# One transposing DMA for both tiles of a set of queries or keys, and other lots for the loop's tasks

**Profiler page.** The page is one execution under the profiler, slowest core; times in us unless marked ns, Lnnn a source line. Parts: engine busy times, 40 slices in busy tenths (PEclk is TensorE's granted clock), DMA queues, the critical chain, the costliest instruction groups (busy, mean ns, idle before and its releaser), DMA issues.

```text
span 163.4 us, 3665 instructions; the slowest of 8 cores (161.0 to 163.4 us)
## 1 busy us (share of the span) xinstructions
PE 124.2 (76%) x1374; PEld 63.0 (39%) x1374; DVE 90.8 (56%) x296; ACT 103.3 (63%) x125; POOL 67.7 (41%) x154
## 2 busy tenths in 40 slices
PE   7993489585798059879998798798999898869500
PEld 7982144323433024334443332334434643334300
DVE  6659859876147601476587856535456239522440
ACT  3154576447599324969998774675899399968000
POOL 7777656643235832466934894020323023300000
PEclk9999556759999955999999999999999999999965
DMA  5797000332310142112231224320110200110100
GB/s 130 207 280 255 28 6 0 72 72 52 72 27 4 32 80 48 25 23 54 48 76 24 49 52 88 72 52 0 26 28 0 48 4 4 24 26 6 32 0 20
DMA packets 23433, 8.78 MB, mean 54 GB/s; under 512 B 20141, under 2 KB 22957, under 8 KB 23406
## 3 DMA queue, kind: packets, MB, share of 16 engines
q1 hardware_dynamic: 23118, 8.29, 21.5%
q10 hardware_dynamic: 288, 0.16, 0.6%
HBM read 3.67 MB, written 0.13 MB: 23 GB/s over the span
## 4 chain that ended last, share of the span: by engine, by line
PE 32%; issue 18%; DVE 17%; POOL 14%; DMA 7%; SPq 4%; ACT 3%; POOLq 1%; DVEq 0%; ACTq 0%
PE f_pq L2458 25%; PE f_sc L2458 6%; SPq L1816 4%; DMA f_q_oth<-f_s_q 3%; POOL f_qn L2307 3%; DMA f_k_oth<-f_s_k 3%; POOL f_s_q L1762 3%; POOL f_s_q L1764 3%; ACT f_e_sb L2438 3%; DVE f_qko L1911 2%; DVE f_vo L1913 2%; DMA f_q_later<-f_s_q 2%; DVE f_x_sb L2140 1%; POOL f_qko L2328 1%; POOL f_sqo L2294 1%
## 5 line engine op out<-in xcount | busy, mean ns | idle before, releaser
L2438 ACT ACTIVATE f_e_sb<-f_sc 128x1536 f32<-128x1536 f32 (+1 forms) x63 | 88.3, 1441 | 31.9 <-PE f_sc L2458 31.7
L2458 PE MATMUL f_pq<-f_e_sb,f_vo 128*18 128x256 f32 (+3 forms) x560 | 39.7, 393 | 0.4 <-ACT f_e_sb L2438 0.2
L2458 PE MATMUL f_sc<-f_q_oth,f_k_oth 32*128 32x256 f16 x280 | 20.7, 275 | 10.6 <-DMA f_q_later<-f_s_q 6.4
L2022 DVE RECIPROCAL f_rden<-f_pq 128x20 f32<-128x20 f32 (+1 forms) x20 | 5.5, 274 | 31.7 <-PE f_pq L2458 31.6
L2458 PEld LDWEIGHTS f_pq<-f_e_sb,f_vo 128*18 128x18 f32 (+3 forms) x560 | 13.1, 102 | 15.5 <-issue 9.1
L2458 PE MATMUL f_pq<-f_late_s,f_o_t 128*128 128x170 f32 (+3 forms) x80 | 15.9, 324 | 2.0 <-DVE f_o_t L2008 1.9
L2458 PEld LDWEIGHTS f_sc<-f_q_oth,f_k_oth 32*128 32x128 f16 x280 | 7.4, 93 | 24.6 <-issue 15.0
L2458 PEld LDWEIGHTS f_pq<-f_late_s,f_o_t 128*128 128x128 f32 x80 | 11.8, 203 | 11.2 <-issue 9.3
L2458 PE MATMUL f_pq<-f_e_sb,f_v 128*9 128x256 f32 (+2 forms) x192 | 15.2, 443 | 0.6 <-DVE f_res L2026 0.6
L2328 POOL TENSOR_TENSOR f_qko<-f_qko,f_reso 128x160 f32<-128x160 f32 x7 | 3.7, 524 | 27.0 <-DVE f_reso L2026 27.0
L2008 DVE COPY f_o_t<-f_pq 128x256 f32<-128x256 f32 x20 | 8.4, 422 | 7.3 <-PE f_pq L2458 7.1
(11 more groups left out here) (198 smaller groups left out, 184.7 us busy)
## 6 DMA issues: line engine op xcount, KB each, us to landing
f_late_s<-in_late SPq DMA_DIRECT2D x1, 1017.0 KB, 12.0
f_x_sb<-in_x SPq DMA_DIRECT2D x1, 512.0 KB, 9.5
f_xt<-in_x_t SPq DMA_DIRECT2D x1, 512.0 KB, 11.0
f_q_oth<-f_s_q SPq DMA_TRANSPOSE x28, 2.4
f_x_sb<-in_x SPq DMA_DIRECT2D x2, 128.0 KB, 5.5
f_x_sb<-in_x SPq DMA_DIRECT2D x1, 256.0 KB, 6.1
f_xt<-in_x_t SPq DMA_DIRECT2D x1, 256.0 KB, 6.4
f_k_oth<-f_s_k SPq DMA_TRANSPOSE x14, 2.4
```

What stands on the lines that cost most here:

```text
L2022: steps.done(dve.reciprocal(over, wide[:, :, :, w - 1]))
L2438: act.activation(e_sb[:, i % LOTS, 0:n, :], sc[:, bank:bank + n, :], ACT.Exp, scale=1.0 / (Q_SCALE * K_SCALE)).then_inc(exp_done, 1)
L2458: return pe.matmul(out_, l, r, start=start, stop=stop)
```

**Old kernel.**

| what | before |
|---|---|
| time, median of 3 runs | 169.05 us (166.05 to 171.05) |
| profiled execution, its own time | 165.42 us |
| its span on the slowest core | 163.4 us (other cores from 161.0) |
| mean granted TensorE clock, by core | 0.886 to 0.907 |
| PE busy | 124.2 us, 76% of the span |
| ACT busy | 103.3 us, 63%, of which exponentials 88.3 us |
| DVE busy | 90.8 us, 56% |
| POOL busy | 67.7 us, 41% |
| transposing DMAs | 32 for queries, 14 for keys |

**Computes.**

```python
# x: (8, 256, 128) f32, 16 heads of 8; every LN has its own weights
xn = layernorm(x)
q, kk, v = _ln(xn, lna) @ Wq.T + bq, _ln(xn, lnb) @ Wk.T, _ln(xn, lnb) @ Wv.T + bv
def step(carry, i):                      # three rounds
    qp, kp, vp = qcur @ lq_w.T + lq_b, k_full @ lk_w.T + lk_b, v_full @ lv_w.T + lv_b   # 8x8 by head
    sq, sk = _ln(qp, lnc_w) * tscale, _ln(kp, lnd_w)
    scores = einsum('bhqd,bhkd->bhqk', sq, sk) / sqrt(8)
    out = einsum('bhqk,bhkd->bhqd', softmax(scores), vp)
    diff = mean(abs(out - prev))         # over all batches and heads: decides on stopping and window
    qcur = qcur + out
s = attn_out @ Wo.T + bo
g = silu(ffn(xn))                        # ffn: one of 64 weight columns a block, by argmax of a small net
return x + s * g
```

**Change tried.** The places of a tile of keys or queries of the other batches become 12 (`PH`) where 10 are used, so that a tile fills three blocks of 128 columns and both tiles lie in a row. One DMA transposes the 6 (own batch: 8) blocks of a set, where two DMAs transposed 3 (4) each. The turned tiles are stored with the tile index outside the group index, and PE's operands are views with a further dimension. The splitting is done by `split_slots`, which leaves the two unused places out. The semaphores count 16 a set instead of 32. Apart from that, the lag with which the scaled queries of an update are made goes from 6 lots to 3 (`NORMS_AT`), the projections of batches 5, 6 and 7 move from lots 19, 26, 28 to 21, 25, 29, and the feed-forward tasks move by one to three lots.

```diff
--- before.py
+++ after.py
@@ -97,6 +97,7 @@
 SETW = 3
 LOTS = 6
 GQ, GO = H // 4, 3
+PH = 4 * GO
 
 Q_SCALE, K_SCALE = 1024.0, 256.0
 SPREAD_MAX = 80.0
@@ -152,8 +153,8 @@
 
 
 TURN_AT = {n: UNIT_SET[n] + 1 for n in range(len(O_UNITS))}
-PROJECT_AT = {2: 1, 3: 3, 4: 12, 5: 19, 6: 26, 7: 28}
-OWN_AT = {('r', 0): 4, ('x', 0): 31, ('lr', 0): 32, ('lg', 0): 34, ('lg', 1): 35, ('f', 0): 37, ('h', 0): 38, ('f', 1): 39, ('h', 1): 40, ('f', 2): 41, ('h', 2): 45, ('f', 3): 46, ('h', 3): 48, ('rs', 0): 49}
+PROJECT_AT = {2: 1, 3: 3, 4: 12, 5: 21, 6: 25, 7: 29}
+OWN_AT = {('r', 0): 7, ('x', 0): 32, ('lr', 0): 33, ('lg', 0): 34, ('lg', 1): 35, ('f', 0): 38, ('h', 0): 39, ('f', 1): 40, ('h', 1): 41, ('f', 2): 46, ('h', 2): 48, ('f', 3): 49, ('h', 3): 50, ('rs', 0): 52}
 LAST_R1 = max(n for n, (s, u) in enumerate(O_UNITS) if STEPS[s][0] == 1)
 LAST_OWN = max(n for n, (s, u) in enumerate(O_UNITS) if STEPS[s][0] == 2)
 OWN_AT["d", 0] = TURN_AT[LAST_R1] + 1
@@ -212,7 +213,7 @@
 SUMS_AT, SUMMED = ordered(1, 2)
 GUESSES_AT, GUESSED = ordered(2, 3)
 REFINES_AT, REFINED = ordered(2, 3)
-NORMS_AT, NORMED = ordered(3, 6)
+NORMS_AT, NORMED = ordered(3, 3)
 QUERIES = NORMED
 assert sorted(QUERIES + [(0, 0)]) == sorted(STEPS)
 QBUF = 3
@@ -1639,11 +1640,11 @@
         kn = sb("kn", [P, 2, QT * OH * CD])
         s0 = sb("s0", [P, 2, GQ, QT, 4 * SLOT], F16)
         s_q = sb("s_q", [P, QBUF, QT * H * SLOT], F16)
-        s_k = sb("s_k", [P, KBUF, (QT * OH + 2) * SLOT], F16)
+        s_k = sb("s_k", [P, KBUF, QT * PH * SLOT], F16)
         qk_own = sb("qk_own", [P, GQ, 2, T], F16)
-        q_later = sb("q_later", [P, ITERS - 1, GQ, T], F16)
-        q_oth = sb("q_oth", [P, 2 * (B - 1), GO, T], F16)
-        k_oth = sb("k_oth", [P, B - 1, GO, T], F16)
+        q_later = sb("q_later", [P, ITERS - 1, QT * GQ, P], F16)
+        q_oth = sb("q_oth", [P, 2 * (B - 1), QT * GO, P], F16)
+        k_oth = sb("k_oth", [P, B - 1, QT * GO, P], F16)
         e_sb = sb("e_sb", [P, LOTS, SETW, QT * T])
         o_t = sb("o_t", [P, 2, T])
         rden = sb("rden", [P, 2, QT * OH])
@@ -1728,14 +1729,39 @@
         def bank(task):
             return pq[:, BANK_OF[task], :]
 
+        def later_queries(r, b):
+
+            return q_later[:, r - 1] if b == 0 else q_oth[:, r * (B - 1) + b - 1]
+
         def queries_of(r, b):
 
+            if r == 0 and b == 0:
+                return qk_own[:, :, 0, :].rearrange("p g (q t) -> p g q t", q=QT)
+            return later_queries(r, b).rearrange("p (q g) t -> p g q t", q=QT)
+
+        def keys_of(b):
             if b == 0:
-                return q_later[:, r - 1] if r else qk_own[:, :, 0, :]
-            return q_oth[:, r * (B - 1) + b - 1]
-
-        def keys_of(b):
-            return qk_own[:, :, 1, :] if b == 0 else k_oth[:, b - 1]
+                return qk_own[:, :, 1, :].rearrange("p g (q t) -> p g q t", q=QT)
+            return k_oth[:, b - 1].rearrange("p (q g) t -> p g q t", q=QT)
+
+        def in_slots(v, b):
+
+            return v[:, 0:QT * (H if b == 0 else PH) * SLOT].rearrange("p (q h x) -> p q h x", q=QT, x=SLOT)\
+                [:, :, 0:heads_of(b), :]
+
+        def split_slots(steps, v, b, values, keys):
+
+            eng = steps.eng
+            v = in_slots(v, b)
+            values = values.rearrange("p (q h c) -> p q h c", q=QT, c=CD)
+            if keys:
+                high, low = v[:, :, :, 0:2 * CD].rearrange("p q h (a z) -> p q h a z", a=2), v[:, :, :, 2 * CD:3 * CD]
+            else:
+                high = v[:, :, :, 0:4 * CD].rearrange("p q h (a z) -> p q h a z", a=2)[:, :, :, :, 0:CD]
+                low = v[:, :, :, CD:2 * CD]
+            steps.done(eng.tensor_copy(high, values.unsqueeze(3).to_broadcast([P, QT, heads_of(b), 2, CD])))
+            steps.wait()
+            return eng.tensor_tensor(low, values, high[:, :, :, 0, :], ALU.subtract)
 
         def slots(v):
             return v.rearrange("p (m x) -> p m x", x=SLOT)
@@ -1809,21 +1835,13 @@
 
             def turn_queries(qi):
                 r, b = QUERIES[qi]
-                groups = GQ if b == 0 else GO
                 sp.wait_ge(q_split, qi + 1)
-                for q in range(QT):
-                    at = q * heads_of(b) * SLOT
-                    sp.dma_start_transpose(queries_of(r, b)[:, :, q * P:(q + 1) * P],
-                                           s_q[:, qi % QBUF, at:at + groups * P])\
-                      .then_inc(q_turned[qi % QBUF], 16)
+                sp.dma_start_transpose(later_queries(r, b), s_q[:, qi % QBUF, 0:QT * (GO if b else GQ) * P])\
+                  .then_inc(q_turned[qi % QBUF], 16)
 
             def turn_keys(b):
                 sp.wait_ge(k_split, b)
-                for q in range(QT):
-                    at = q * OH * SLOT
-                    sp.dma_start_transpose(keys_of(b)[:, :, q * P:(q + 1) * P],
-                                           s_k[:, (b - 1) % KBUF, at:at + GO * P])\
-                      .then_inc(k_turned[(b - 1) % KBUF], 16)
+                sp.dma_start_transpose(k_oth[:, b - 1], s_k[:, (b - 1) % KBUF, :]).then_inc(k_turned[(b - 1) % KBUF], 16)
 
             for qi, (r, b) in enumerate(QUERIES):
                 turn_queries(qi)
@@ -2151,7 +2169,7 @@
                 dve.wait_ge(slots_set, 1)
                 steps.done(dve.tensor_tensor(heads_in(values), heads_in(columns(b, 0)), each(y[:, 0:m], m), ALU.mult))
                 steps.wait()
-                split(steps, query_parts(s_q[:, qi % QBUF, 0:m * SLOT]), values).then_inc(q_split, 1)
+                split_slots(steps, s_q[:, qi % QBUF, :], b, values, False).then_inc(q_split, 1)
 
             for i in range(LOTS_ALL):
                 if in_front(i):
@@ -2308,15 +2326,15 @@
                                                   ALU.mult))
                     steps.wait()
                     if qi >= QBUF:
-                        pool.wait_ge(q_turned[qi % QBUF], 16 * QT * (qi // QBUF))
-                    split(steps, query_parts(s_q[:, qi % QBUF, 0:m * SLOT]), values).then_inc(q_split, 1)
+                        pool.wait_ge(q_turned[qi % QBUF], 16 * (qi // QBUF))
+                    split_slots(steps, s_q[:, qi % QBUF, :], b, values, False).then_inc(q_split, 1)
                 if r == 0:
                     values = kn[:, b % 2, :]
                     steps.done(pool.tensor_tensor(heads_in(values), heads_in(columns(b, 1)), each(y[:, m:], m), ALU.mult))
                     steps.wait()
                     if b > KBUF:
-                        pool.wait_ge(k_turned[(b - 1) % KBUF], 16 * QT * ((b - 1) // KBUF))
-                    split(steps, key_parts(s_k[:, (b - 1) % KBUF, 0:m * SLOT]), values).then_inc(k_split, 1)
+                        pool.wait_ge(k_turned[(b - 1) % KBUF], 16 * ((b - 1) // KBUF))
+                    split_slots(steps, s_k[:, (b - 1) % KBUF, :], b, values, True).then_inc(k_split, 1)
 
             def update(u):
 
@@ -2539,15 +2557,15 @@
                             pe.wait_ge(own_in[h // 4], 1)
                     elif h == 0:
                         qi = QUERIES.index((r, b))
-                        pe.wait_ge(q_turned[qi % QBUF], 16 * QT * (qi // QBUF + 1))
+                        pe.wait_ge(q_turned[qi % QBUF], 16 * (qi // QBUF + 1))
                         if r == 0:
-                            pe.wait_ge(k_turned[(b - 1) % KBUF], 16 * QT * ((b - 1) // KBUF + 1))
+                            pe.wait_ge(k_turned[(b - 1) % KBUF], 16 * ((b - 1) // KBUF + 1))
                 for k in range(QT):
                     for j, (s, h) in enumerate(some):
                         r, b = STEPS[s]
                         rows = slice(SLOT * (h % 4), SLOT * (h % 4) + SLOT)
-                        last = mm(sc[:, at + j, k * T:(k + 1) * T], keys_of(b)[rows, h // 4, k * P:(k + 1) * P],
-                                  queries_of(r, b)[rows, h // 4, :])
+                        last = mm(sc[:, at + j, k * T:(k + 1) * T].rearrange("p (q t) -> p q t", q=QT),
+                                  keys_of(b)[rows, h // 4, k, :], queries_of(r, b)[rows, h // 4, :, :])
                 last.then_inc(sc_full, 1)
 
             def outputs(c):
```

**Effect.** The edit cost 331.1% of the run time.

The kernel after takes 718.81 us (median of 10 runs, 716.03 to 723.48) against 169.71 us (166.05 to 173.1). The ratio is 4.311, with a 95% interval of 4.286 to 4.336. Ratios here are of fast runs alone, since in some executions, whatever the kernel, the cores of a die show a lower granted clock and take some per cent longer.

A forecast was written before the change was run, and what follows sets the result against it. Bound taken: PE, stopping for turned queries and keys. Terms: 2.5 + 3.9 + 1.2 + 1 = 8.6 us, some 2 us taken back, so 6.5 us of 169.05; likeliest 162.5 us, range 157.5 to 168 us.

The forecast's parts named there:

- the moved tasks: Across the kernel: together with ACT, busy 88 us with exponentials, they take back some 2 us of the summed gain.
- the other terms: Gains summed before the take-back: keys 2.5, queries of round 1 3.9, slow clock 1.2, later waits 1; together 8.6 us.
- The way to the slow side: Merged issue lasts as long as two, landing 1 us later, POOL delays later squares: 170 us; chance of slower 0.06.
- a merged DMA costs hardly more: Transposing DMAs: six or eight blocks cost hardly more than three or four (1.26 us), so each set is complete 1.2 us sooner.
- The keys: PE's 3.6 us wait for keys behind two query issues: keys come 2.5 us sooner, about 2.5 us of it goes.
- The later waits: PE's later waits, after those for keys and for round 1, batch 0: they give 1 us.
- The gain of the order: Round 1, batch 0: POOL begins queries 2.7 us sooner; with 1.2 us from the DMA, PE's 6.4 us wait becomes about 2.5.
- slow clock behind PE's stop: Chain from 59 to 65 us: a clock near half carries about 2.5 us; half comes back, 1.2 us in the sum.

**Why the prediction was wrong.**

**The main cause.** The kernel after runs two programs, one behind the other, and the second takes about 562 us of 718. A task that prepares the matrix for turning an output into an update of the queries was moved from lot 4 to lot 7, behind the first use of the matrix at lot 5: the trace shows the matrix read at 33.28 us and written at 36.39 us, where before it was written at 31.69 and read at 36.40 us. Half of the own batch's heads keep their old queries, the sum of changes between rounds falls short of the bound of a convergence test, and the test sends every core to the general program. Moving this one entry in the kernel before, with nothing else changed, gave 725.63 us in one run, against 168.17; putting it back in the kernel after gave 163.46 us, 0.976 (0.970 to 0.983) of before. The account of the change had named the feed-forward tasks and the projections, but not this task.

**The step that failed.** The prediction spoke of "the moved tasks" as something that, with ACT's load, takes back some 2 us of the gain of the other terms. It priced their time and didn't ask what they produce and who reads it; the runs showed 562 us for one of them. In this kernel the order of the tasks by lots is all that keeps the matrix's write ahead of its first read; no semaphore is set for the matrix. The lots were in the diff, and the lot of the first turned output follows from the tables that the diff leaves alone.

**The branch that was left out.** The prediction took the time for that of the first program. The kernel has a second one behind a value computed from data, and the page of the kernel before can't show it, as it isn't run there. The way to the slow side that the prediction named (issues that last as long as two, 170 us) has nothing to do with it. How near the branch was: with the sum of changes counted 2% short, five of the eight cores of the kernel before ran the general program (spans of 717.7 to 723.1 us) and three didn't. With the sum counted 1.15 times in the kernel after, none did, and it took 162.96 us.

**Not the merged DMA.** It was the natural suspect, as the own batch alone has sets of eight blocks and its values alone went wrong. The merged DMAs with the old lots took 162.92 us, 0.973 (0.967 to 0.980) of before.

**What held.** That a merged DMA costs hardly more: the issue took 1.20 us for six and 1.22 us for eight blocks, against 1.26 and 1.27 for three and four, and the landing came 2.7 us after the start of the issue and not 2.4. A set of two DMAs needed 1.26 + 2.4 = 3.7 us, so 1.0 us is saved a set, where 1.2 was forecast. The Trainium skill, page "DMA: Bandwidth & Descriptors", section "Rules for kernel authors", says to coalesce many small transfers into one large one, and that under 64 KB one pays mostly for overhead. The DMAs merged here moved 96 KB or 128 KB each (three or four blocks of 128 x 128 two-byte values), more than that, and merging still paid: twice the data in one DMA cost 0.3 us more, and a second DMA 1.3 us more.

**The keys were mis-sized.** The forecast was that keys are there 2.5 us sooner and that about 2.5 of PE's 3.6 us of waiting for them go. With the merged DMAs alone PE began with the second key set 2.9 us sooner on the slowest core and 1.5 us sooner in the median of the cores, and its waits for keys went from a median of 3.2 us to one of 2.4 us, since PE came to the later sets sooner too. The later waits, for which 1 us was forecast, gave 1.4 us or more: with the merged DMAs alone those for other batches' queries went from 1.9 to 2.5 us to 0.5 us.

**The gain of the order was mis-sized.** The prediction made the queries of round 1 come 2.7 us sooner by a lag of 3 lots in place of 6, its largest term, and let half of 2.5 us of slow clock behind PE's stop come back. With the convergence test out of the way the whole change is worth 0.975 to 0.976, the DMAs alone 0.973, and the lots alone 1.010 (1.001 to 1.020), so in the time the new order gave nothing. What the prediction described did come: PE's wait for the queries of round 1 fell from 6.4 us to 3.0 to 3.3 us with the lots alone and to 2.6 or 2.7 us with both (cores 0 to 3; 2.5 was forecast), and the mean granted clock from 55 to 66 us rose from 0.62 to 0.81 and 0.83. At 100 us PE was ahead: 816 matmuls done with both, 800 with the merged DMAs alone. At 136 us it was behind: 1211 and 1221. With the lots alone it had done 810 at 100 us, where the kernel before had done 780, and at 136 us 1165, where that had done 1181. Core 2 with the lots alone shows how: PE stopped 2.0 us for queries at 122 us, 0.6 us before the change, and then the granted clock was 0.65 and 0.50 for 12 us, where it had stayed at 1.00. That the stop brought the clock down is read from their order in time; no run separates them. The prediction followed one set to the end of its stop, and not the lead that came of it to the end of the kernel.

**Luck in the number.** The first program gained 4 us (2.4% of 168), where the forecast was 6.5 us. That 163.46 us lies so near the likeliest 162.5 us is partly luck, as two errors offset each other. The order and the clock behind it, 3.9 of the 8.6 us summed up, gave nothing in the time, and the merged DMAs alone gave 4.5 us (2.7% of 168), where the other terms come to 4.7 us less the 2 us taken back. The time before was also 168.17 us beside these runs and not 169.05.

**What to carry to other kernels.**

A table of lots is also a table of dependences. Before pricing a moved task, name what it writes and who reads it first, and look for the semaphore between them; where only the order of two lists protects the read, the move can change values without a race or a hang. Then look for branches that depend on data: a kernel with a fast path and a fallback has two times, and small faults show as the second one. Where a profile has suddenly new lines and several times the instructions, look for the boundary between the programs first and at the waits later.

When two parts of a change aim at the same wait, measure each alone: the merged DMA carried all the gain here. And a wait that has shrunk is not yet time saved: the new order shortened the wait that it aimed at by 3 us or more, was ahead for a hundred microseconds, and lost the lead in a stretch that nobody had looked at. Counting the matmuls done at a few points of time shows where a lead goes.

**What the runs showed of the hardware.**

A transposing DMA's issue took nearly the same time for three, four, six and eight blocks of 128 columns (medians of 1.26, 1.27, 1.20 and 1.22 us). I had expected "hardly more"; it was slightly less, and part of that is the core: on core 5, where the 1.20 and 1.22 were taken, it was 1.23 and 1.24 us before. Single issues took longer, up to 2.64 us.

The landing isn't always 2.7 us after the issue: the second key set of the kernel with the merged DMAs alone was issued at 34.68 us and let PE go at 39.02 us, 4.3 us later, and the same set before, whose second issue began at 37.24 us, at 41.91 us, 4.7 us later. Other cores of the same executions got it after 2.9 us and 2.5 us (issued at 34.43 us, PE going on at 37.37; second issue at 36.94 us, PE at 39.47). What held it isn't shown; no run was made for it.

In the kernel before PE stopped 5.0 to 6.5 us for the queries of round 1, to about 58 us, and the mean granted clock from 55 to 66 us was 0.55 to 0.69 on the eight cores. Where the stop was 2.6 or 2.7 us (the whole change with the task put back), it was 0.72 to 1.00.
